# Asking for own rows, turned weights and x2 one slot ahead, and storing the next batch's normed rows last

## The edit

SyncE loads the own rows of tile n+1 (in the last slot of a batch, from the other table) and what tile n+1-26 needs to be finished during slot n, rather than in its own slot. The first such loads are made ahead of the loops; the last six slots, with three tiles to finish in each, keep their loads in the slot. The store of the next batch's normed rows moves in SyncE's order from ahead of the x2 store to the end of the slot (`prepare == 1`), or to behind the store of the finished tile (`prepare == 2`). On ScalarE, the normalisations of `prepare == 2` move ahead of the mask.

```diff
--- before.py
+++ after.py
@@ -320,13 +320,15 @@
             for i in range(PAIRS):
                 pair(B - 1, i, 0, True, i < MIX_PAIRS)
 
-        def over_batches_by_table(eng, pair):
+        def over_batches_by_table(eng, pair, first_finish=None):
 
 
             pair(0, 0, 1, False, 0)
             pairs(eng, 0, 1, pair, False, 0)
             with eng.Fori(0, MIX_PAIRS) as i:
                 pair(1, i, 1, False, 1)
+            if first_finish:
+                first_finish()
             pairs(eng, 1, MIX_PAIRS, pair, True, 1)
             with eng.Fori(0, (B - 4) // 2) as j:
                 for own in range(2):
@@ -417,6 +419,7 @@
             for m in range(3, 6):
                 load_adjacency(m)
             sp.wait_ge(first_table_stored, 16 * TILES // CHUNK)
+            sp.dma_start(xn_t[:, 0, :], tables[0][0:P, :]).then_inc(xn_landed[0], 16)
 
             def load_to_finish(m, s, loads):
 
@@ -427,6 +430,14 @@
                 sp.wait_ge(x2_stored[s], 16 * loads + 16)
                 sp.dma_start(x2_back[:, s, :], x2_rows[bass.ds(m * P, P), :]).then_inc(x2_landed[s], 16)
 
+            def store_normed(i, s, p, prepare, own):
+
+                for slot, q in to_normalise(p, s, prepare):
+                    row = (2 * i + s if prepare == 1 else 2 * (i + s) + slot) * P
+                    sp.wait_ge(normed_ready, 2 * q + slot + 1)
+                    sp.dma_start(tables[1 - own][bass.ds(row, P), :], ln_out[:, slot, :]
+                                 ).then_inc(table_stored[slot], 16)
+
             def store_finished(m, s):
                 sp.wait_ge(out_ready, m + 3)
                 sp.dma_start(out_rows[bass.ds(m * P, P), :], out_t[:, s, :]).then_inc(out_stored[s], 16)
@@ -436,14 +447,21 @@
                 for s in range(2):
                     n = 2 * p + s
 
-                    sp.wait_ge(xn_free, n + 1)
-                    sp.wait_ge(table_stored[s], 16 * (p + 2))
-                    sp.dma_start(xn_t[:, s, :], tables[own][bass.ds((2 * i + s) * P, P), :]).then_inc(xn_landed[s], 16)
+                    if exists(n + 1):
+                        ends = isinstance(i, int) and i == PAIRS - 1 and s == 1
+                        table, row = (tables[1 - own], 0) if ends else (tables[own], (2 * i + s + 1) * P)
+                        sp.wait_ge(xn_free, n + 2)
+                        sp.wait_ge(table_stored[1 - s], 16 * (p + s + 2))
+                        sp.dma_start(xn_t[:, 1 - s, :], table[bass.ds(row, P), :]).then_inc(xn_landed[1 - s], 16)
                     ending = to_finish(n, p, s) if finish else []
-                    for j, (m, slot, q) in enumerate(ending):
-                        if j >= 2:
-                            store_finished(m - 2, slot)
-                        load_to_finish(m, slot, q + 1)
+                    if isinstance(n, int) and n >= CATCH_UP:
+                        for j, (m, slot, q) in enumerate(ending):
+                            if j >= 2:
+                                store_finished(m - 2, slot)
+                            if n > CATCH_UP or j > 0:
+                                load_to_finish(m, slot, q + 1)
+                    elif finish:
+                        load_to_finish(n + 1 - LAG, 1 - s, p + s - LAG // 2 + 1)
                     if exists(n + 1):
 
                         sp.wait_ge(x_free, n + 1)
@@ -454,22 +472,20 @@
                         sp.wait_ge(normed_ready, 2 * q + slot - 1)
                         sp.dma_start(ln_x[:, slot, :], x_rows[bass.ds((2 * q + slot) * P, P), :]
                                      ).then_inc(lnx_landed[slot], 16)
-                    for slot, q in to_normalise(p, s, prepare):
-
-                        row = (2 * i + s if prepare == 1 else 2 * (i + s) + slot) * P
-                        sp.wait_ge(normed_ready, 2 * q + slot + 1)
-                        sp.dma_start(tables[1 - own][bass.ds(row, P), :], ln_out[:, slot, :]
-                                     ).then_inc(table_stored[slot], 16)
                     sp.wait_ge(x2_ready, n + 1)
                     sp.dma_start(x2_rows[bass.ds(n * P, P), :], x2[:, s, :]).then_inc(x2_stored[s], 16)
                     for m, slot, q in ending[-2:]:
                         store_finished(m, slot)
+                    if prepare == 2:
+                        store_normed(i, s, p, prepare, own)
                     if exists(n + 6):
 
                         sp.wait_ge(adj_used, n + 6)
                         sp.dma_start(adj_t[:, :], adj_rows[bass.ds((n + 6) * P, P), :]).then_inc(adj_landed, 16)
-
-            over_batches_by_table(sp, pair)
+                    if prepare == 1:
+                        store_normed(i, s, p, prepare, own)
+
+            over_batches_by_table(sp, pair, lambda: load_to_finish(0, 0, 1))
             sp.wait_ge(gather_free, TOTAL + 2)
             for s in range(2):
                 sp.wait_ge(swt_stored[s], 16 * (TOTAL // 2 + 1))
@@ -1015,10 +1031,14 @@
                                          ACT.Copy).then_inc(xn2t_ready, 1)
                     if exists(n - 1):
                         keep_turned(n - 1, 1 - s, p - 1 + s)
+                    if prepare == 2:
+                        for slot, q in to_normalise(p, s, prepare):
+                            normalise1(2 * q + slot, slot, q)
                     if exists(n + 5):
                         make_mask(n + 5)
-                    for slot, q in to_normalise(p, s, prepare):
-                        normalise1(2 * q + slot, slot, q)
+                    if prepare == 1:
+                        for slot, q in to_normalise(p, s, prepare):
+                            normalise1(2 * q + slot, slot, q)
                     if mixing:
                         mix_steps(b, i, s, 2)
```

## The program it belongs to

```python
def gnn(A, X, W, b):                       # A: adjacency (8, 2048, 2048), X: layernorm(x)
    mask = A != 0
    vals, idx = top_k(where(mask, -arange(N), -inf), 25)   # the first 25 neighbours of a row
    agg = X[idx].max(axis=2)               # invalid ones count as -inf
    agg = where(mask.sum(-1) <= 25, maximum(agg, 0), agg)
    return relu(concat([X, agg]) @ W + b)  # W: 512 x 256

def ffn(x, ...):                           # x: layernorm of the x after gnn
    fx, xm = x @ W_fx.T + b_fx, x @ W_x.T + b_x            # 8 heads of 64
    sw = softmax((xm @ W_slice.T + b_slice) / temp)        # 64 slices per head
    st = einsum(fx, sw) / (sw.sum over tokens + 1e-5)      # 64 slice tokens per batch
    ot = hydra(st)                         # two-way state-space scan over the 64 tokens
    out = einsum(ot, sw)                   # back to the tokens
    return out @ out_w.T + out_b

x = x + gnn(adj, layernorm(x), gnn_W, gnn_b)
x = x + ffn(layernorm(x), ...)             # x: (8, 2048, 256) float32
```

## The kernel as it stood

| what | value |
|---|---|
| time, median of 3 (lowest to highest) | 4585.6 us (4579.03 to 4593.53) |
| the profiled execution, and its span | 4577.62 us, 4575.7 us |
| mean granted TensorE clock | 0.696 |
| busy: GpSimd, VectorE, TensorE, ScalarE | 3066.5, 2973.3, 2436.4, 1852.1 us |
| idle ahead of L708 on VectorE, for L1121 on TensorE | 961.5 us, 108 waits |
| idle ahead of L1175 on TensorE, for the load of sb_xn_t | 966.7 us, 117 waits |
| idle ahead of L1003 on ScalarE, for L1187 on TensorE | 1677.5 us, 128 waits |
| sb_sw_cur<-turned_weights, from issue to landing, median | 5.8 us |

### Its profile

One profiled execution on the slowest core, in us unless ns is written; L12 is line 12 of the kernel. 1 busy time (PEld: TensorE's weight loads), 2 busy tenths in 40 slices (PEclk: granted clock), 3 DMA queues, 4 the chain that ended last, 5 costly groups with the idle time before them and its releaser, 6 DMA issues.

```text
span 4575.7 us, 39596 instructions
## 1 busy us (share of the span) xinstructions
PE 2436.4 (53%) x7632; PEld 1361.0 (30%) x7632; DVE 2973.3 (65%) x5402; ACT 1852.1 (40%) x5388; POOL 3066.5 (67%) x3252
## 2 busy tenths in 40 slices
PE   2454455545555455554555545555455554575657
PEld 1222223322233222332232323223223232243335
DVE  6766676666665666655666566665666666678652
ACT  3444434444443444334434344443444434434320
POOL 6777777766766667666666666766667666677750
PEclk7666666667767677666776666766677666777877
DMA  6555544455544555445554455544555445555542
GB/s 226 173 173 172 172 156 155 150 168 175 167 152 152 172 170 170 152 149 173 168 162 148 150 163 179 171 149 153 163 175 169 149 155 166 176 179 170 190 144 76
DMA packets 342597, 747.15 MB, mean 163 GB/s; under 512 B 73179, under 2 KB 189407, under 8 KB 325984
## 3 DMA queue, kind: packets, MB, share of 16 engines
q0 software_dynamic: 153600, 419.64, 30.8%
q1 hardware_dynamic: 170336, 291.51, 18.2%
q10 hardware_dynamic: 18432, 33.56, 2.0%
HBM read 660.53 MB, written 83.89 MB: 163 GB/s over the span
## 4 chain that ended last, share of the span: by engine, by line
PE 24%; ACT 20%; DMA 15%; DVE 10%; issue 9%; POOL 8%; ACTq 6%; SPq 5%; DVEq 3%; POOLq 0%
DMA sb_sw_cur<-turned_weights 10%; ACT sb_mask L960 9%; POOL sb_gathered L562 8%; PE bank L1121 8%; ACTq L940 4%; DMA sb_xn_t<-normed_table 4%; PE bank L1141 4%; ACT sb_swt_out L980 3%; PE bank L1192 2%; DVE sb_keys L591 1%; DVE sb_top_keys L586 1%; ACT sb_ln_out L952 1%; ACT sb_ln_out L943 1%; PE bank L1138 1%; SPq L470 1%
## 5 line engine op out<-in xcount | busy, mean ns | idle before, releaser
L562 POOL DMA_INDIRECT sb_gathered<-normed_table,sb_indices x3200 | 3054.7, 955 | 1363.8 <-issue 1015.1
L737 DVE TENSOR_REDUCE sb_agg<-sb_gathered 128x256 f32<-128x6400 f32 x128 | 1419.0, 11086 | 12.3 <-DMA sb_gathered<-normed_table,sb_indices 11.7
L1003 ACT ACTIVATE sb_h_t<-bank 128x512 f32<-128x512 f32 x128 | 76.4, 597 | 1677.5 <-PE bank L1187 1677.5
L708 DVE TENSOR_TENSOR sb_out_t<-sb_x_back,bank 128x256 f32<-128x256 f32 x112 | 47.2, 421 | 961.6 <-PE bank L1121 961.5
L1175 PE MATMUL bank<-sb_ident,sb_xn_t 128*128 128x128 f32 x256 | 84.9, 435 | 979.3 <-DMA sb_xn_t<-normed_table 966.7
L1131 PE MATMUL bank<-sb_mask,sb_pack 128*128 128x256 bf16 x1024 | 240.3, 416 | 622.8 <-ACT sb_mask L963 547.1
L960 ACT ACTIVATE sb_mask<-sb_adj_t 128x2048 bf16<-128x2048 int32 x128 | 504.7, 3943 | 113.2 <-ACT sb_swt_out L980 78.3
L1121 PE MATMUL bank<-sb_mix,sb_sw_cur 128*128 128x256 f32 x896 | 394.5, 617 | 65.6 <-DMA sb_sw_cur<-turned_weights 40.6
L1192 PE MATMUL bank<-sb_gnn_w,sb_h_t 128*128 128x256 f32 x1024 | 340.5, 490 | 87.9 <-ACT sb_h_t L1003 87.9
L1131 PEld LDWEIGHTS bank<-sb_mask,sb_pack 128*128 128x128 bf16 x1024 | 132.1, 140 | 773.9 <-ACT sb_mask L963 367.2
L1175 PEld LDWEIGHTS bank<-sb_ident,sb_xn_t 128*128 128x128 f32 x256 | 36.8, 202 | 1045.7 <-issue 647.5
(11 more groups left out here) (200 smaller groups left out, 3660.7 us busy)
## 6 DMA issues: line engine op xcount, KB each, us to landing
sb_adj_t<-in_adj SPq DMA_DIRECT2D x128, 1024.0 KB, 5.7
sb_gathered<-normed_table,sb_indices POOLq DMA_INDIRECT x3200
turned_weights<-sb_swt_out ACTq DMA_DIRECT2D x128, 256.0 KB, 2.3
sb_sw_cur<-turned_weights SPq DMA_DIRECT2D x112, 256.0 KB, 5.8
sb_x_t<-in_x SPq DMA_DIRECT2D x128, 128.0 KB, 6.0
sb_xn_t<-normed_table SPq DMA_DIRECT2D x128, 128.0 KB, 5.4
x_rows<-sb_x SPq DMA_DIRECT2D x128, 128.0 KB, 2.4
sb_ln_x<-in_x SPq DMA_DIRECT2D x112, 128.0 KB, 5.4
```

Source lines behind the costliest of these rows:

```text
L562: pool.indirect_dma_start(out=gathered[:, s, k * C:(k + 1) * C], out_offset=None, in_=tables[own], in_offset=bass.IndirectOffsetOnAxis(ap= ...
L737: v.tensor_reduce(agg[:, :], gathered[:, s, :].rearrange("p (k c) -> p c k", k=S), AX_X, ALU.max).then_inc(gather_free, 1)
```

## Measured

Run time went down by 8.2%.

The kernel after takes 4210.3 us (median of 4 runs, 4208.84 to 4211.07); the kernel before, beside it on the same chip, took 4582.3 us. The ratio is 0.9185, 95% interval 0.9166 to 0.9205: 372 us less.

What follows compares the result with a forecast made beforehand. GpSimd's gathers were taken to bound the kernel: 4585.6 us minus 347.5 us of its waits (298.7 for VectorE, 48.8 for the table) is 4238, plus a few us of leftover waits, so 4245 us, range 4200 to 4350.

Steps and rivals of the forecast that it cites:

- GpSimd bounds the kernel, at 1.25 us a gather: GpSimd's 3,200 gathers: without waits a gather takes 1.25 us, so 25 make a slot of 31.3 us, against 36.0 now.
- VectorE would be under it, at about 27 us: VectorE's slot: about 36 us less 8.9 us of waiting for finished tiles is about 27, under GpSimd's 31.3.
- the late asking for the weights: SyncE asks for L1121's weights only in the same slot, behind normed store and adjacency load; VectorE waits 961.5 us.
- The last normalisations ahead of the mask: ScalarE, two slots per batch: about 7 us put ahead of a mask, where room exists, serving the 48.8 us table wait.
- The sum, 347.5 us: GpSimd's waits expected to go: 298.7 us for VectorE's maximum plus 48.8 for stored normed rows; 4585.6 minus 347.5 is 4238.
- the idle time called issue: Ahead of GpSimd's gathers: an idle of about 0.3 us each beside 0.95 us of work, kept in the 1.25 us cadence.
- leftover waits: A few us kept on top of 4238 us, for batches whose token mixing lengthens VectorE's slot; forecast 4245 us.
- The other side: SyncE waits for ScalarE at slot end, delaying loads: 1 us in each of 128 slots, 4,714 us; chance of slower 0.02.

## Afterwards

### Why the prediction was right, and where it was short

**The main cause.** A slot is the time in which every engine does its share for one tile of 128 rows. In the kernel before, the slots of VectorE, TensorE, ScalarE and SyncE formed a ring. ScalarE's last work of a slot released SyncE's store of the normed rows; behind that stood the loads for the next slot, of the tile's own normed rows and of the turned softmax weights of the tile to be finished; TensorE's multiplication by these weights released VectorE, which had the next tile's maximum behind it, and this in turn freed a buffer for GpSimd's gathers. From 2100 to 2600 us the ring took 36.0 us a slot where 25 gathers need 31.4. Asking for the loads a slot ahead cuts the ring open: with only that done the kernel took 4203.4 us against 4580.8 before, GpSimd waited 1.9 us for VectorE instead of 298.7, and the gathers ran at 1.26 us each. That they are the limit was shown by leaving out one of the 25 of each tile: 162 us less, 1.27 us for each. The loss lay only in the 86 slots in which tiles are finished and rows are normalised for a next batch as well: the last batch, without the latter, took 505 us for its 400 gathers before the change already, and 503 after it.

**GpSimd bounds the kernel, at 1.25 us a gather.** Right. The stretch without finished tiles had shown 360 gathers in 450 us; the kernel after has 397 in 500 us, and its first and last gather lie 4,030 us apart. This floor is what made the forecast firm: it needed only that the other engines' slots fall under 31.3 us.

**VectorE would be under it, at about 27 us.** Right in its outcome: it waits for gathered rows in 117 of 128 slots of the kernel after, 774.2 us in total or 6.6 us a time.

**The cause named was the late asking for the weights.** Right, but only half told. In the kernel before TensorE stood 966.7 us for the own rows, which were loaded just ahead of the weights, and only 40.6 us more for the weights themselves:

```profile
PE bank L1121 <- DMA sb_sw_cur<-turned_weights: 40.6, 75, 2.1
```

Both loads count: with only the weights ahead TensorE still waited 472.1 us for the own rows, with only the own rows ahead 429.3 us for the weights. The prediction named both the queueing behind the adjacency load and the lead, and put the gain on the lead; the other half of the change would nearly have done. With the store moved last and no load ahead the kernel took 4268.1 us, 6.9 of the 8.2%: the loads that TensorE waits for were then issued 0.8 instead of 2.4 us behind the store, and the 1 MB adjacency load no longer directly in front of them. Moving that load alone behind them, in the kernel before, gave 4322.0 us, with the own rows landing in 3.4 us in place of 5.4 and asked for one issue earlier. The two halves of the change don't add: each shortens the ring's slots over nearly the same distance, down to the same floor. The Trainium skill, "DMA: Bandwidth & Descriptors", section "Queues, rings and completion order", says that one engine's ring on each DMA engine is consumed in ring order; the trace agrees with it, with the 2.0 us by which the landing fell when the large load no longer preceded, though no run tells waiting in the ring from sharing the DMA engines with the large load.

**The last normalisations ahead of the mask would serve the table wait.** Not needed. GpSimd's waits for stored rows of the normed table fell from 48.8 to 1.8 us with the change, but with ScalarE's and SyncE's old order, and the loads ahead, there were none at all: they were the same ring's lateness showing at a batch's start. That there was room for it was right: the new order on ScalarE adds 75 us to TensorE's waits for the mask, 5 to 6 us in each of 14 slots where the prediction said about 7, and GpSimd isn't held up by it.

**The sum, 347.5 us, was too small by 25 us.** The sum counted only GpSimd's waits with a name. The term that was mis-sized is the idle time called issue, taken as GpSimd's own gap that stays: it fell from 1015.1 to 990.2 us. In the kernel before 7 gaps of it, beyond the one at the start, are waits that the profile put down to nobody: 46.4 us. One of them, ahead of the second gather here (start us, us, idle before it):

```profile
2195.08 0.95 POOL L562 DMA_INDIRECT sb_gathered<-normed_table,sb_indices  x1 [0.30 <-issue]
2206.02 0.95 POOL L562 DMA_INDIRECT sb_gathered<-normed_table,sb_indices  x1 [10.00 <-issue]
```

Against them stand some 20 us of usual gaps of 0.3 us that were counted among the named waits. All idle time ahead of GpSimd's gathers together (busy us, mean ns of one, then the idle us, before and after):

```profile
L562 POOL DMA_INDIRECT sb_gathered<-normed_table,sb_indices x3200 | 3054.7, 955 | 1363.8 <-issue 1015.1
...
L578 POOL DMA_INDIRECT sb_gathered<-normed_table,sb_indices x3200 | 3056.0, 955 | 993.6 <-issue 990.2
```

These 370.2 us are nearly the whole gain of 372. The forecast of 4245 us added 7 us to the sum's 4238 for leftover waits; 3.3 us were left. The 25 us and these 7 us make up most of the 35 us by which 4210.3 lies under it.

**The other side, that loads would come late behind SyncE's wait for ScalarE at the end of a slot, at 1 us a slot or more.** It did not come. SyncE waits for ScalarE's normed rows 515.8 us in the kernel after, where it was 2997.7; the loads behind this wait are for a slot later, and only 4 waits for their landing are left, for the weights, 6.9 us in all.

### What to carry to other kernels

Find the engine with the steadiest cadence and a stretch where it runs undisturbed: its floor bounds both the gain and the risk of a change elsewhere. Then compare the total idle time in front of that engine, not only the waits with a name. When one engine issues all loads in program order, look at what stands directly in front of a load that somebody waits for, a wait or a large transfer; moving one of them may be worth nearly as much as a deeper prefetch, and the gains of two such cures don't add once the floor is reached.

### What the runs showed of the hardware

A 128 KB load issued 0.7 us after a 1 MB load on SyncE's queue landed in 5.4 us (median), and in 3.4 us with the large one issued behind it: 2.0 us less, in a kernel whose DMA engines were busy about half of the time. An indirect gather of 128 rows of 1 KB occupies GpSimd for 0.95 us with 0.30 us before the next, and this cadence of 1.25 to 1.26 us hardly changed with the DMA engines' busy share: 360 gathers in 450 us at 0.53, 400 in 505 us at 0.57, 398 in 500 us at 0.60. Why the kernel with the lead alone is 7 us faster than the one with both halves (4203.4 and 4210.3 us, taken at two times, with overlapping intervals of the ratios) stays open; in the profiles most of it, 5.6 us, is GpSimd's busy time, 3062.3 against 3067.9 us.
